# Statistics of x taken in the stages that write it, for six layer normalisations of a two-layer perceiver

### What is the reference?

```python
def _layernorm(x, axis=-1, eps=1e-05):
    m = jnp.mean(x, axis=axis, keepdims=True)
    v = jnp.var(x, axis=axis, keepdims=True)
    return (x - m) / jnp.sqrt(v + eps)

x = x + L0_xattn(ctx, ctx, _layernorm(x), mask)   # 257 context rows a sequence
x = x + L0_attn(_layernorm(x))                    # chunked delta rule, filters, gates
x = x + L0_ffn(_layernorm(x))                     # one of 7 experts, and a shared one
x = x + L1_xattn(_layernorm(x), ctx, ctx, mask)
x = x + L1_attn(_layernorm(x))                    # ends in a norm over each sequence
x = x + L1_ffn(_layernorm(x))                     # two of 8 experts
```

### What does the change do?

Every stage that writes `x` now also takes the statistics (`bn_stats`) of the tiles it has written, on VectorE, one addition late. They go to a tile `env.stats` that is kept through the kernel and are counted on a kept semaphore. The normalisation only waits for that count; the first one still takes the statistics itself, since x comes from DRAM. The moments, the root and the reciprocal are found for all 32 tiles at once. VectorE normalises all four tiles of every even block and three of every odd one, so 28 of 32, before 24.

```diff
+def count_rows(nc, env, tiles):
+    for t in tiles:
+        nc.vector.bn_stats(env.stats[:, bass.ds(t, 1), :, :].rearrange("p t a b -> p (t a b)"),
+                           env.x[:, bass.ds(t, 1), :].rearrange("p t d -> p (t d)")).then_inc(env.counted, 1)
...
@@ layernorm, VectorE
-            statistics(0)
-            moments(0)
-            statistics(1)
-            scales(0)
-            moments(1)
-            dve.wait_ge(rstd_ready, 1)
-            normalize(0)
-            scales(1)
-            dve.wait_ge(rstd_ready, 2)
-            normalize(1)
+            if arrivals is not None:
+                for h in range(PARTS):
                     dve.wait_ge(arrivals[h], 16)
+                    count_rows(nc, env, range(h * PT, (h + 1) * PT))
+            dve.wait_ge(env.counted, env.counts)
+            even, odd = stats[:, :, 0, :], stats[:, :, 1, :]
+            st.then(nc.vector.tensor_tensor(apart[:, :], even[:, :, 1], odd[:, :, 1], ALU.subtract))
+            st.then(nc.vector.tensor_tensor(square[:, :], even[:, :, 2], odd[:, :, 2], ALU.add)).wait()
+            st.then(nc.vector.scalar_tensor_tensor(apart[:, :], apart[:, :], D / 4.0, apart[:, :], ALU.mult, ALU.mult))
+            st.then(nc.vector.tensor_tensor(mean[:, :], even[:, :, 1], odd[:, :, 1], ALU.add)).wait()
+            nc.vector.tensor_tensor(square[:, :], square[:, :], apart[:, :], ALU.add).then_inc(square_ready, 1)
+            st.then(nc.vector.tensor_scalar(mean[:, :], mean[:, :], 0.5, None, ALU.mult))
+            dve.wait_ge(std_ready, 1)
+            st.then(nc.vector.reciprocal(rstd[:, :], std[:, :])).wait()
+            nc.vector.scalar_tensor_tensor(shift[:, :], mean[:, :], -1.0, rstd[:, :], ALU.mult, ALU.mult).then_inc(rstd_ready, 1)
+            for n in range(NB):
+                for t in range(n * GRP, n * GRP + (LAST if by_act(n) else GRP)):
+                    last = nc.vector.tensor_scalar(xln[:, t, :], x[:, t, :], mean[:, t:t + 1], rstd[:, t:t + 1], ALU.subtract, ALU.mult)
+                last.then_inc(normal_v, 1)
...
@@ layernorm, ScalarE
+            act.wait_ge(rstd_ready, 1)
+            normalize(1)
             for n in range(NB):
+                save(n)
+                if n + 3 < NB:
+                    normalize(n + 3)
...
@@ L0 cross-attention, 32 steps, right behind the addition to x
+                if is_tile(n - 1):
+                    dve.wait_ge(added, n)
+                    count_rows(nc, env, [n - 1])
...
@@ L0 delta attention, 8 blocks of four tiles, right behind the addition
+                if not isinstance(n, int) or n >= 1:
+                    dve.wait_ge(added, n)
+                    count_rows(nc, env, [TILES * (n - 1) + t for t in range(TILES)])
+                if isinstance(n, int) and n == NB - 1:
+                    dve.wait_ge(added, NB)
+                    count_rows(nc, env, [TILES * n + t for t in range(TILES)])
...
@@ L0 feed-forward, 8 blocks of four tiles
+                if m >= 1:
+                    dve.wait_ge(collected, m)
+                    count_rows(nc, env, range((m - 1) * TILES_BLK, m * TILES_BLK))
+                if m == NB - 1:
+                    dve.wait_ge(collected, NB)
+                    count_rows(nc, env, range(m * TILES_BLK, NT))
...
@@ L1 cross-attention, 32 steps
+                if is_tile(i - 2):
+                    dve.wait_ge(added, i - 1)
+                    count_rows(nc, env, [i - 2])
...
@@ L1 self-attention, the closing additions, 8 blocks in two halves
+                    if n >= 1:
+                        dve.wait_ge(joined, n)
+                        count_rows(nc, env, range((n - 1) * GRP, n * GRP))
+            dve.wait_ge(joined, NB)
+            count_rows(nc, env, range((NB - 1) * GRP, NT))
```

More of the change, by code:

```diff
@@ L133, in setup @@
     env.x_here = [env.semaphores.keep(f"x_here{h}") for h in range(LN_PARTS)]
+    env.stats = sb("stats", [P, NT, 2, 3])
+    env.counted = env.semaphores.keep("rows_counted")
+    env.counts = 0
     with ExitStack() as own:
@@ L176, in layernorm @@
     BANKS = 4
+    env.counts += NT
     with ExitStack() as own:
         sb, ps, sem = make_alloc(env, own)
-        stats = sb(name + "_stats", [P, NT, 2, 3])
+        stats = env.stats
         mean = sb(name + "_mean", [P, NT])
@@ L192, in layernorm, with by_act @@
         x, xln = env.x, env.xln
-        BLOCKS_PART = NB // PARTS
+        LAST = GRP - 1
+        def by_act(n):
+            return n % 2 == 1
         @block.gpsimd
@@ L208, in _ @@
             st = Steps(dve, own_step)
-            def statistics(h):
-                if arrivals is not None:
+            if arrivals is not None:
+                for h in range(PARTS):
                     dve.wait_ge(arrivals[h], 16)
[L213 to L237, removed]
@@ L250, in _ @@
         @block.scalar
         def _(act):
[L252 to L255, removed]
             def normalize(n):
-                t = n * GRP + 3
-                act.wait_ge(rstd_ready, n // BLOCKS_PART + 1)
-                nc.scalar.activation(xln[:, t, :], x[:, t, :], ACT.Identity, bias=shift[:, t:t + 1], scale=rstd[:, t:t + 1]).then_inc(normal_a, 1)
+                if by_act(n):
+                    t = n * GRP + LAST
+                    nc.scalar.activation(xln[:, t, :], x[:, t, :], ACT.Identity, bias=shift[:, t:t + 1], scale=rstd[:, t:t + 1]).then_inc(normal_a, 1)
@@ L264, in save @@
                 nc.scalar.activation(env.xlnT[:, n * BLK:(n + 1) * BLK], pT[:, n % BANKS, :], ACT.Copy).then_inc(stored, 1)
-            root(0)
-            root(1)
+            act.wait_ge(square_ready, 1)
+            nc.scalar.activation(std[:, :], square[:, :], ACT.Sqrt, bias=env.eps5[:, :], scale=1.0 / D).then_inc(std_ready, 1)
+            act.wait_ge(rstd_ready, 1)
+            normalize(1)
             for n in range(NB):
[L269 to L272, removed]
+                save(n)
+                if n + 3 < NB:
+                    normalize(n + 3)
         @block.tensor
@@ L277, in _ @@
                 pe.wait_ge(normal_v, n + 1)
-                pe.wait_ge(normal_a, n + 1)
+                if by_act(n):
+                    pe.wait_ge(normal_a, n // 2 + 1)
                 if n >= BANKS:
@@ L613, in step @@
                 shares(i - 1, o)
-            steps(dve, step, 0, NT + 2)
+            steps(dve, step, 0, NT + 3)
         @block.tensor
@@ L2208, in collect @@
                     dve.wait_ge(added, m - NB // 2 + 1)
-                nc.vector.tensor_tensor(env.x[:, g, :], env.x[:, g, :], y[:, g, 0, :], ALU.add)
+                nc.vector.tensor_tensor(env.x[:, g, :], env.x[:, g, :], y[:, g, 0, :], ALU.add).then_inc(collected, 1)
+                if m >= 1:
[4 more added lines that the diff above has]
+                    count_rows(nc, env, range(m * TILES_BLK, NT))
         shared_expert(0, lambda pool: scatter_rows(pool, r, 0, lambda k, t: env.xln[:, t, :], scattered), weigh)
         run_slots(nc, env, r, 0)
-        weighed = env.semaphores.new("e_weighed")
+        weighed, collected = env.semaphores.new("e_weighed"), env.semaphores.new("e_collected")
         shared_expert(1, lambda pool: fetch_rows(pool, r, 0, y, fetched), collect)
@@ L2548, in _ @@
                     step(QUAD * k + j, j)
-            for i in range(NT - QUAD, NT + 1):
+            for i in range(NT - QUAD, NT + 2):
                 step(i, i % QUAD)
@@ L2944, in self_attention_norm @@
         std_ready, rstd_ready, scaled_a, scaled_v = sem("d_std_ready"), sem("d_rstd_ready"), sem("d_scaled_a"), sem("d_scaled_v")
+        joined = sem("d_n_joined")
         block = own.enter_context(nc.Block())
@@ L3025, in _ @@
                     dve.wait_ge(scaled_a, n + 1)
-                    nc.vector.tensor_tensor(env.x[:, g, :], env.x[:, g, :], y[:, g, :], ALU.add)
+                    nc.vector.tensor_tensor(env.x[:, g, :], env.x[:, g, :], y[:, g, :], ALU.add).then_inc(joined, 1)
+                    if n >= 1:
[3 more added lines that the diff above has]
+            count_rows(nc, env, range((NB - 1) * GRP, NT))
 LAYERS = [
```

### What does the profiler show before the change?

One profiled execution on the slowest core, in us unless ns is written; L12 is line 12 of the kernel. 1 busy time (PEld: TensorE's weight loads), 2 busy tenths in 40 slices (PEclk: granted clock), 3 DMA queues, 4 the chain that ended last, 5 costly groups with the idle time before them and its releaser, 6 DMA issues. The chain is left out here.

```text
span 1976.3 us, 58735 instructions
## 1 busy us (share of the span) xinstructions
PE 1435.8 (73%) x21570; PEld 1100.9 (56%) x21570; DVE 1245.4 (63%) x3904; ACT 985.3 (50%) x2620; POOL 618.9 (31%) x636
## 2 busy tenths in 40 slices
PE   3888898888687279996599985786418853079890
PEld 2666666665566156665279944554216641079890
DVE  5899998997587945554535536346108967446562
ACT  3888888886453255542325413665106543045450
POOL 2445555553111043431230060110005510560606
PEclk8999999999698689987699996998759976589995
DMA  6333232330103000001311115242370223122323
GB/s 143 66 69 88 69 86 77 78 78 2 19 2 133 28 2 1 1 0 48 96 42 47 45 45 113 86 146 71 73 179 5 42 44 88 37 87 64 93 60 86
DMA packets 155627, 125.46 MB, mean 63 GB/s; under 512 B 18680, under 2 KB 145472, under 8 KB 155456
## 3 DMA queue, kind: packets, MB, share of 16 engines
q1 hardware_dynamic: 149312, 110.44, 21.6%
q0 software_dynamic: 6144, 12.60, 2.2%
HBM read 90.46 MB, written 32.54 MB: 62 GB/s over the span
## 5 line engine op out<-in xcount | busy, mean ns | idle before, releaser
L469 ACT ACTIVATE a_prob<-a_prob,a_bias 128x256 f32<-128x256 f32 x512 | 252.9, 497 | 15.4 <-DVE a_score_l L552 15.4
L532 DVE CUSTOM_DVE_ANT_0 a_prob<-a_pS,a_mask_f 128x256 f32<-128x256 f32 x512 | 186.2, 420 | 29.7 <-PE a_pS L658 20.1
L433 POOL TENSOR_TENSOR a_spreader<-a_share,a_qmask 128x512 f32<-128x512 f32 x64 | 65.8, 1048 | 193.6 <-DVE a_share L569 193.6
L426 POOL TENSOR_SCALAR a_mask_f<-a_mask_i 128x1028 f32<-128x1028 int32 x32 | 118.9, 3716 | 5.1 <-issue 2.5
L658 PE MATMUL a_pS<-a_ctxT,a_q_heads 32*32 32x256 f32 x4096 | 98.2, 392 | 25.3 <-ACT a_ctxT L456 12.3
L2086 POOL DMA_INDIRECT f_rows<-f_slots_out,f_slot x64 | 62.4, 974 | 128.2 <-issue 74.7
L669 PE MATMUL a_pA<-ident,a_prob 128*128 128x128 f32 x512 | 95.5, 310 | 5.6 <-ACT a_probT L478 4.5
L469 ACT ACTIVATION_READ_ACCUMULATOR a_prob<-a_prob,a_bias 128x1 f32 x512 | 96.8, 189 | 0.0
L669 PEld LDWEIGHTS a_pA<-ident,a_prob 128*128 128x128 f32 x512 | 71.5, 208 | 45.3 <-issue 44.0
L559 DVE COPY a_probT<-a_pB 128x512 f32<-128x512 f32 x128 | 88.0, 688 | 5.9 <-PE a_pB L673 5.9
L2748 POOL TENSOR_TENSOR d_qx<-d_qs,d_jmask 128x512 f32<-128x512 f32 x32 | 33.4, 1043 | 174.5 <-ACT d_qs L2783 174.4
(11 more groups left out here) (531 smaller groups left out, 4251.7 us busy)
## 6 DMA issues: line engine op xcount, KB each, us to landing
a_mask_i<-in_mask_Bx1xSxS_ik SPq DMA_DIRECT2D x128, 128.5 KB, 4.1
a_ctx_n<-in_ctx SPq DMA_DIRECT2D x32, 512.0 KB, 4.3
c_ctx_n<-in_ctx SPq DMA_DIRECT2D x32, 512.0 KB, 3.8
f_slots_in<-zero SPq DMA_DIRECT2D x20, 256.0 KB, 3.1
f_rows<-f_slots_in SPq DMA_DIRECT2D x80, 64.0 KB, 1.8
f_slots_out<-f_res SPq DMA_DIRECT2D x80, 64.0 KB, 1.5
e_slots_in<-zero SPq DMA_DIRECT2D x10, 256.0 KB, 3.0
e_rows<-e_slots_in SPq DMA_DIRECT2D x40, 64.0 KB, 1.8
```

The costliest lines, as they stand in the source:

```text
L426: nc.gpsimd.tensor_scalar(mask_f[:, s, :, :], mask_i[:, o, :, :], 0.0, MASKED, ALU.is_equal, ALU.mult).then_inc(maskf_ready, 1)
L433: last = nc.gpsimd.tensor_tensor(spreader[:, w, :, :], bcast(share[:, s, w, :], 2, S), bcast(qmask[:, :], 1, BG), ALU.mult)
L469: last = nc.scalar.activation(prob[:, s, b, g, :], prob[:, s, b, g, :], ACT.Exp, bias=bias[:, s, m:m + 1], scale=SCALE, accum_out=total[:, ...
L532: last = nc.vector.tensor_tensor_reduce(prob[:, s, b, g, :], pS[:, g, e, :], mask_f[:, s, b, 0:KC * P], 1.0, LOWEST, ALU.add, ALU.max, top ...
```

### How long did it take before?

| | us |
|---|---|
| median of 3 runs | 1990.35 (1979.83 to 1992.8) |
| the profiled execution | 1978.28, span 1976.3 |
| busy: TensorE matmul / VectorE / ScalarE / GpSimd | 1435.8 / 1245.4 / 985.3 / 618.9 |

### What was predicted before the run?

Normalisation blocks were taken as paced by VectorE's statistics, or by SyncE's bandwidth-paced issues. Blocks save 24 us, stages cost 18 to 19, a net gain of about 6: 1984 us, between 1973 and 1996.

### Faster or slower?

The edit saved 0.55% of the run time.

| | before | after |
|---|---|---|
| median of 20 runs | 1988.62 us (1975.19 to 1996.21) | 1974.86 us (1966.10 to 1987.90) |
| ratio | | 0.9945, 95% interval 0.9928 to 0.9962 |
| the profiled execution | 1978.28 us, span 1976.3 | 1979.68 us, span 1977.8 |

The change makes the kernel 0.55% faster, some 11 us by the ratio (the medians differ by 13.8 us). So stages are compared here, not spans, and over all traces of the study.

What follows compares the result with a forecast made beforehand.

Steps and rivals of the forecast that it cites:

- the one block that keeps its statistics: First normalisation block, ahead of L0 cross-attention: keeps its statistics but pairs the moments, saving 1.3 us.
- The block is held by SyncE where much is loaded: Blocks ahead of L0 feed-forward and L1 cross-attention: SyncE's issues, paced by bandwidth, limit savings to 1.0 and 0 us.
- What the change takes out of the blocks: Six normalisation blocks: savings of 1.3, 7.7, 1.0, 0, 7.7 and 6.7 us, 24 us in all.
- moments, root and reciprocal: In a normalisation block without statistics: these steps for all tiles take 1.5 us of a 10.3 us block.
- the load of ScalarE's table: A table load that the statistics used to cover may show, half a microsecond here and there.
- The cost in L0 cross-attention: L0 cross-attention loop: the new instruction costs perhaps 0.3 us in each of 32 steps, little absorbed, 9 us.
- The rival: L0 cross-attention: ring delayed 1 us a step, stage loses 32 us, kernel about 2006; slower by over 1%: chance 0.06.
- The cost in L0 feed-forward: L0 feed-forward: the last eight statistics stand behind the stage's last addition and cost 1.6 us.
- The other stages: Statistics cost 4 us in L1 self-attention, 2.5 in delta attention and 1 in L1 cross-attention, the last two with tails.

### Why was the prediction right, and which of its terms were mis-sized?

The forecast was 1984 us, a gain of about 6 us over six normalisation blocks and five stages; the kernel took 1974.86 us, and the gain is 11 us by the ratio. It moved the way that was forecast. The measured time is 9 us below the forecast and within 2 us of the lower end of its range; of the 9 us nearly 2 are that the kernel before had measured 1990.35 us then and 1988.62 later. Most steps hold, and two costs were mis-sized by much.

**The main cause.** The kernel became faster because of the new form of the normalisation block: moments and scales of all 32 tiles at once, with 28 tiles normalised on VectorE and 4 on ScalarE. With the new form alone, and every block taking its own statistics, the kernel took 0.9954 (0.9934 to 0.9975) of the time before; with the statistics moved alone it took 0.9995 (0.9970 to 1.0021); with both, 0.9945 (0.9928 to 0.9962). The moved statistics are not idle, though: what they gain in some places they lose in others. With the new form and only the statistics of the two cross-attentions moved, the kernel took 0.9895 (0.9867 to 0.9923).

**How the form gains: mostly behind VectorE.** A block with all its statistics in it, and not held by SyncE, went from 18.1 or more to 17.0 us. In the one ahead of delta attention the time from the first statistics to VectorE's last tile even rose from 15.0 to 15.4 us, as VectorE normalises four tiles more; the time from there to ScalarE's last copy fell from 3.4 to 1.4 us, as ScalarE has 4 tiles to normalise beside its 8 copies and no longer 8. Moments, root and scales, done once instead of twice, give VectorE back half a microsecond (2.3 to 1.8 us): its additions on 128x32 take 0.21 us each, and those on 128x16 took 0.18. The Trainium skill says, in "VectorE: DVE Perf Modes", section "The TRN2 errata — SBUF-src ops pay a fixed extra latency per instruction", that such operations are slow by a fixed cost and not by a factor; by that rule the trace agrees, 0.03 us more for twice the elements. No run separates the parts of the form. The forecast gave it 1.3 us in the one block that keeps its statistics; that block went from 18.1 (two traces) to 17.5 us.

**The block is held by SyncE where much is loaded: right.** The prediction gave the blocks ahead of L0 feed-forward and L1 cross-attention 1 and 0 us, because SyncE's issues end there with the block, paced by bandwidth. They took 17.5 and 21.1 us, where they took 18.3 and 18.6, and 20.8 and 20.9. During those issues the DMA engines were fully busy, at 340 and 279 GB/s. It was tested: with four loads, whose issues take 10 us together, issued one block later, the second block fell from 21.1 to 11.0 us; the kernel took 0.9910 (0.9878 to 0.9941) of before.

**What the change takes out of the blocks: right.** The forecast was 24 us for form and statistics together, with 7.7, 7.7 and 6.7 us in three blocks. These measured 7.5, 7.4 and 6.3 us, and all six 22.4 (112.4 to 90.0). Within them moments, root and reciprocal took 2.1 us where the forecast had 1.5. In the block ahead of delta attention 0.3 us of that is the load of ScalarE's table (1.28 us), which the statistics used to cover, as the forecast had thought possible.

**The cost in L0 cross-attention: mis-sized, 2 us and not 9.** The step was that each of 32 statistics costs 0.3 us, little of it absorbed, as VectorE is busy 90% of the loop. It takes 0.20 us of VectorE and lengthens the stage by 2.0 us, 0.06 us a step (470.7 us in three traces without, 472.7 in five with). The rival, a ring delayed by 1 us a step, would have cost 32 us. What took in the rest is not VectorE's wait for the scores: from 40 to 480 us of the span it was 16.6 to 20.1 us in the traces without these statistics and 18.5 to 20.2 in those with them. VectorE's small additions on `a_top` took less in sum, 24.0 to 24.5 us without and 20.8 to 22.2 with, and the gaps before its work on the scores to which the profile gives no releaser fell from 9.0 or more to 8.5 or less. Why those additions became shorter was not tried.

**The cost in L0 feed-forward: mis-sized, 11 us and not 1.6.** The step was that only the last eight statistics, behind the last addition, are exposed. All 32 are. Twenty stand in three rounds of the shared expert, where TensorE waits for a product that VectorE makes behind them, and twelve behind the last round, where TensorE's work is done. With statistics the stage took 257.4 to 259.9 us in three traces, without 246.4 to 250.6 in five. VectorE's extra work is 6.4 us of it. In the trace of the changed kernel, against the one with these statistics put back into the block behind, 2.5 us come on top, all in two rounds with a lower granted clock. In one of them TensorE waited 2.23 us instead of 1.46, then took 1.94 and 1.92 us for two pairs of products that take 1.13 and 1.02, at a granted clock of 0.57 in those 4 us, which is a mix of the two levels 1.2 and 2.4 GHz. The Trainium skill says in "TensorE: Matmul & The Clock Gate", section "Part 1: The HAM clock gate", that the throttled state is the default and activity releases it; the trace agrees in that the slow products stand behind the longest idle time of the round. The length of the wait does not settle it by itself: in the next round a wait of 3.00 us was followed by products at full speed in this trace, and at half speed in two other kernels with the same statistics there. The normalisation block behind this stage could give nothing in return, as SyncE holds it. With these statistics put back into that block the kernel took 0.9891 (0.9851 to 0.9931) of before, beside the 0.9895 with only the cross-attentions' moved.

**The other stages: nothing against the forecast.** L1 self-attention was given 4 us and took 3.8 (263.2 against 259.4, means), delta attention 2.5 and 2.2 (its two short traces left out), L1 cross-attention 1 and 0.7. Traces of one kernel differ by as much: the kernel before took 258.0 and 262.8 us in L1 self-attention, 148.4 and 146.7 in L1 cross-attention. So these sizes agree but are not shown.

**The sum.** By the traces, moving the statistics costs the stages 11.0 + 2.0 + 2.2 + 0.7 + 3.8 = 19.7 us and gives the blocks 16.7 (106.6 to 90.0), and moved alone they show no gain in the timing. The two mis-sized terms nearly cancel, 7 us less and 9 us more. That the total came out the way it was forecast owes something to this luck: with only the cost in L0 feed-forward as it measured, the forecast would have been a loss of 3 us.

**What stays open.** By the traces the new form is worth about 6 us and the moved statistics a loss of 3, by the timings 9 and a gain of 2. The interval of the form alone reaches down to 5 us, and those of the other ratios are as wide, so the two accounts don't contradict each other; but a few microseconds of the 11 are in no stage that the traces could name. The delta attention stage, which took 414 or 416 us in two traces and 423 to 426 in six, with and without statistics, scatters by as much as the whole effect.

### What carries over to other kernels?

Work taken out of a block pays only if it is the chain that ends the block; look first at what else must end with it, SyncE's issues above all. Work moved under another stage can be nearly free even on an engine that is 90% busy (0.06 us of the stage for an instruction of 0.20), and it costs all of itself and more where another engine waits behind it, even at half busy. VectorE's busy share did not tell the two apart. A change with two parts should be timed by its parts: here the reshaped block held the gain, and the moved statistics gained behind the cross-attentions what they lost in L0 feed-forward.

### What did the runs show of the hardware that was not expected?

- Small additions of VectorE cost nearly the same for twice the elements: 0.21 us on 128x32 against 0.18 us on 128x16. Its reciprocal did not: 0.35 us against 0.23 to 0.25.
- Four statistics of 0.2 us each ahead of a product for TensorE lengthened a round by 2.5 us (12.17 to 14.63), as the granted clock of the round fell from 1.00 to 0.88.
- The same wait of TensorE, 3.00 us in the same round of the same stage, was followed by two pairs of products of 1.12 and 1.02 us in one trace and of 2.08 and 1.92 us in another; the round took 13.7 or 16.7 us. What decides it was not tried.
- The delta attention stage took 414 or 424 us with the same code. In a stretch of 120 us over its gates TensorE was busy for 111.2 or 103.3 us, at a mean granted clock of 0.92 or 0.89. What starts the one or the other was not tried.
